# Latent attention: keys' rotary, output block, gate's turn copy and one turned copy in other places of the order

### Which function is being tuned?

```python
q = _rope((x @ Wqa @ Wqb).reshape(b, s, H, D))
kv = (x @ Wkva @ Wkvb).reshape(b, s, KVH, D, 2)
k, v = _rope(kv[..., 0]), kv[..., 1]           # each repeated over 4 heads
scores = jnp.einsum('bqhd,bkhd->bhqk', q, k) * scale
scores = jnp.where(causal[None, None], -jnp.inf, scores)
w = jax.nn.softmax(scores, axis=-1)
out = jnp.einsum('bhqk,bkhd->bqhd', w, v).reshape(b, s, E)
return out @ Wout + bout
# then: gate_logits = layernorm(x) @ Wg + bg; top_k(gate_logits, 2)
```

### What was edited?

It alters four places in the order of three engines; no operation is added or taken away. On PE, the `Wout` matmuls of `c` in part 1 go behind the turns of groups 0 and 1. On ACT, the copy of the gate's turned features `xnG` in part 0 goes behind the exps of group 0. On DVE, in part 1, the copy of group 1's turned tile and the residual addition of `c` go ahead of `choose_rows`; and in part 2 the keys' rotary product goes between the maximum of group 2 and that of group 3.

```diff
--- before.py
+++ after.py
@@ -1509,16 +1509,6 @@
                             ln_turn_out(pe, LN_C + s, high)
                         if live(1):
                             values(a, 0, 0)
-                        if live(2):
-                            pe.wait_ge(c_nrm.sem, c_nrm.after(c))
-                            if live(0):
-                                pe.wait_ge(ln_out.sem, ln_out.after(LN_C + s))
-                            elif live(1):
-                                pe.wait_ge(cv_ev.sem, cv_ev.after(a))
-                            for t in range(NT):
-                                y = low[:, t * P:(t + 1) * P]
-                                mm = pe.matmul(y, con[:, t * P:(t + 1) * P], wout[:, :], start=True, stop=True)
-                            mm.then_inc(c_y.sem, 1)
                     if m == 2:
                         if live(0):
                             pe.wait_ge(lat_ev.sem, lat_ev.after(s))
@@ -1534,8 +1524,18 @@
                             mm.then_inc(c_pq.sem, 1)
                     if live(1):
                         turns(a, m, s - 3 if live(3) else None, (0, 1))
-                        if m:
-                            values(a, m - 1, 1)
+                    if m == 1 and live(2):
+                        pe.wait_ge(c_nrm.sem, c_nrm.after(c))
+                        if live(0):
+                            pe.wait_ge(ln_out.sem, ln_out.after(LN_C + s))
+                        elif live(1):
+                            pe.wait_ge(cv_ev.sem, cv_ev.after(a))
+                        for t in range(NT):
+                            y = low[:, t * P:(t + 1) * P]
+                            mm = pe.matmul(y, con[:, t * P:(t + 1) * P], wout[:, :], start=True, stop=True)
+                        mm.then_inc(c_y.sem, 1)
+                    if m and live(1):
+                        values(a, m - 1, 1)
                     if m == 0 and live(1):
                         if live(0):
                             pe.wait_ge(ln_tok.sem, ln_tok.after(LN_C + s))
@@ -1557,10 +1557,6 @@
                 a = s - 1
                 for m in range(NQ):
                     t, j0, nh, nk = QUADS[m]
-                    if m == 0 and live(3):
-                        act.wait_ge(g_back.sem, g_back.after(s - 3))
-                        act.wait_ge(d_lmm.sem, d_lmm.after(s - 4))
-                        act.activation(xnG, bank[2][:, 0:SEQ], ACT.Copy).then_inc(g_out.sem, 1)
                     if m == 2 and live(0):
                         act.wait_ge(lat_mm.sem, lat_mm.after(s))
                         act.wait_ge(c_pq.sem, c_pq.after(s - 1))
@@ -1583,6 +1579,10 @@
                                 ins = act.activation(cp[:, r, hh * n:(hh + 1) * n], bank[4 + r][:, hh * n:(hh + 1) * n],
                                                      ACT.Exp, bias=cnb[:, r, hh:hh + 1])
                             ins.then_inc(c_exp.sem, 1)
+                        if r == 0 and m == 0 and live(3):
+                            act.wait_ge(g_back.sem, g_back.after(s - 3))
+                            act.wait_ge(d_lmm.sem, d_lmm.after(s - 4))
+                            act.activation(xnG, bank[2][:, 0:SEQ], ACT.Copy).then_inc(g_out.sem, 1)
                         if r == 0 and m == 0 and live(0):
                             ln_keep(act, LN_C + s, bank[0][:, 0:SEQ], acc[:, seq_cols(s)])
                         if r == 0 and m == 1 and live(0):
@@ -1614,6 +1614,15 @@
                 dve.wait_ge(c_nrm.sem, c_nrm.after(a, 1))
                 dve.tensor_tensor(con, bank[1][:, 0:SEQ], crd, ALU.mult).then_inc(c_nrm.sem, 1)
 
+            def turn_keys(s):
+                dve.wait_ge(c_pk.sem, c_pk.after(s))
+                dve.wait_ge(c_ck.sem, c_ck.after(s - 1))
+                dve.tensor_tensor(ct[:, 1, :], bank[0][:, :], rope, ALU.mult).then_inc(c_mk.sem, 1)
+
+            def keep_turned(a, m, r):
+                dve.wait_ge(c_pt.sem, c_pt.after(NG * a + KVH * m + r))
+                dve.tensor_copy(cpT[(NQ * a + m) % 2][r], bank[3][:, :]).then_inc(c_ptd.sem, 1)
+
             dve.tensor_scalar(run, cst("region"), ident[:, 0:1], None, ALU.mult)
             for s, par, live in pairs():
                 a, c = s - 1, s - 2
@@ -1629,6 +1638,10 @@
                                               ALU.max, negate=True).then_inc(c_max.sem, 1)
                             if m == 0 and r == 1 and live(4):
                                 choose_place(dve, s - 4)
+                            if m == 2 and r == 2 and live(0):
+                                turn_keys(s)
+                    elif m == 2 and live(0):
+                        turn_keys(s)
                     elif m == 0 and live(4):
                         choose_place(dve, s - 4)
                     if m == 0:
@@ -1638,17 +1651,15 @@
                         choose_bias(dve, s - 3)
                     elif m == 1 and live(4):
                         dve.sem_inc(d_ch.sem, LOGIT)
+                    if m == 1 and live(1):
+                        keep_turned(a, 1, 1)
+                    if m == 1 and live(2):
+                        dve.wait_ge(c_y.sem, c_y.after(c))
+                        dve.tensor_tensor(acc[:, seq_cols(c)], bank[0][:, 0:SEQ], acc[:, seq_cols(c)], ALU.add).then_inc(c_res.sem, 1)
                     if m == 1 and live(4):
                         choose_rows(dve, s - 4, par)
                     elif m == 1 and live(3):
                         dve.sem_inc(d_ch.sem, ROWS_END - ROWS)
-                    if m == 1 and live(2):
-                        dve.wait_ge(c_y.sem, c_y.after(c))
-                        dve.tensor_tensor(acc[:, seq_cols(c)], bank[0][:, 0:SEQ], acc[:, seq_cols(c)], ALU.add).then_inc(c_res.sem, 1)
-                    if m == 2 and live(0):
-                        dve.wait_ge(c_pk.sem, c_pk.after(s))
-                        dve.wait_ge(c_ck.sem, c_ck.after(s - 1))
-                        dve.tensor_tensor(ct[:, 1, :], bank[0][:, :], rope, ALU.mult).then_inc(c_mk.sem, 1)
                     if m == 2 and live(3):
                         choose_member(dve, s - 3)
                     if m == 2 and live(0):
@@ -1656,9 +1667,8 @@
                         dve.wait_ge(c_cq.sem, c_cq.after(s - 1))
                         dve.tensor_tensor(ct[:, 0, :], bank[0][:, :], rope, ALU.mult).then_inc(c_mq.sem, 1)
                     if live(1):
-                        for r in (1, 3):
-                            dve.wait_ge(c_pt.sem, c_pt.after(NG * a + KVH * m + r))
-                            dve.tensor_copy(cpT[(NQ * a + m) % 2][r], bank[3][:, :]).then_inc(c_ptd.sem, 1)
+                        for r in (1, 3)[m == 1:]:
+                            keep_turned(a, m, r)
                             if m == 0 and r == 1 and live(2):
                                 normalise_values(c)
                     elif m == 0 and live(2):
```

### What did one profiled run look like?

One profiled execution on the slowest core, in us unless ns is written; L12 is line 12 of the kernel. 1 busy time (PEld: TensorE's weight loads), 2 busy tenths in 40 slices (PEclk: granted clock), 3 DMA queues, 4 the chain that ended last, 5 costly groups with the idle time before them and its releaser, 6 DMA issues. The chain is left out here.

```text
span 2121.3 us, 64857 instructions
## 1 busy us (share of the span) xinstructions
PE 1999.5 (94%) x21611; PEld 1396.1 (66%) x21611; DVE 1535.7 (72%) x3516; ACT 1692.7 (80%) x4279; POOL 1455.7 (69%) x1662
## 2 busy tenths in 40 slices
PE   5899999999999999999999999999999998989696
PEld 3566666666666666666666666666666665656486
DVE  7777777777777777777777777777777764788654
ACT  3688888888888888888888888989898985555355
POOL 5777777777777777777777777777777762244343
PEclk9899999999999999999999999999999999999888
DMA  4222232322232222332223232223534242000023
GB/s 111 51 61 63 47 95 58 74 47 64 64 84 63 63 48 62 82 71 60 61 51 88 66 69 53 58 64 84 127 86 98 56 101 84 2 12 12 14 62 107
DMA packets 191396, 138.95 MB, mean 66 GB/s; under 512 B 47758, under 2 KB 183636, under 8 KB 191172
## 3 DMA queue, kind: packets, MB, share of 16 engines
q1 hardware_dynamic: 189028, 133.09, 26.4%
q0 software_dynamic: 2272, 4.72, 0.7%
HBM read 28.36 MB, written 14.96 MB: 20 GB/s over the span
## 5 line engine op out<-in xcount | busy, mean ns | idle before, releaser
L977 ACT ACTIVATE pr<-bank,mx 128x64 f32<-128x64 f32 x1536 | 336.9, 348 | 0.3 <-DVE mx L1080 0.2
L1162 POOL TENSOR_TENSOR qr<-t 128x512 f32<-128x512 f32 x192 | 245.8, 1280 | 119.7 <-DVE t L1060 119.6
L1059 DVE TENSOR_TENSOR t<-bank,rot_t 128x512 f32<-128x512 f32 x384 | 262.9, 685 | 88.5 <-PE bank L814 85.6
L1150 POOL TENSOR_TENSOR qr<-qr,rn 128x512 f32<-128x512 f32 x192 | 200.6, 1045 | 173.1 <-DVE rn L1031 173.1
L1060 DVE TENSOR_TENSOR t<-bank,rot_t 128x512 f32<-128x512 f32 x384 | 261.2, 680 | 0.0
L1165 POOL TENSOR_TENSOR kr<-t 128x512 f32<-128x512 f32 x192 | 245.7, 1280 | 0.4 <-DVE t L1060 0.4
L1168 POOL TENSOR_TENSOR sqh<-sq 128x512 f32<-128x512 f32 x192 | 245.9, 1281 | 0.0
L939 ACT ACTIVATE sq<-bank 128x512 f32<-128x512 f32 x192 | 114.4, 596 | 158.5 <-DVE t L1060 158.3
L985 ACT ACTIVATE kBD<-bank 64x512 f32<-64x512 f32 x384 | 229.0, 596 | 3.1 <-PE bank L532 0.8
L814 PE MATMUL bank<-wqkv,xs 128*128 128x512 f32 x384 | 208.2, 624 | 10.3 <-issue 3.5
L865 PE MATMUL bank<-kBD,qT 128*32 128x128 f32 x6144 | 207.5, 276 | 0.4 <-ACT bank L919 0.3
(11 more groups left out here) (267 smaller groups left out, 4385.3 us busy)
## 6 DMA issues: line engine op xcount, KB each, us to landing
vBD<-vS SPq DMA_DIRECT2D x1152, 64.0 KB, 2.0
vBD<-vS SPq DMA_DIRECT2D x576, 32.0 KB, 1.8
wqkv<-in_L_ffn_Wqkv_dram SPq DMA_DIRECT2D x12, 768.0 KB, 6.5
rows<-const SPq DMA_DIRECT2D x4, 2244.0 KB, 11.1
wo<-in_L_ffn_Wo_dram SPq DMA_DIRECT2D x12, 256.0 KB, 2.9
t<-rows SPq DMA_DIRECT2D x39, 66.0 KB, 1.8
vBD<-in_L_ffn_W_dram SPq DMA_DIRECT2D x1, 2048.0 KB, 8.7
vBD<-in_L_ffn_W_dram SPq DMA_DIRECT2D x8, 256.0 KB, 7.2
```

Source lines behind the costliest of these rows:

```text
L977: ins = act.activation(pr[:, slot % 2, hd, :], bank[5][:, hd * 64:(hd + 1) * 64], ACT.Exp, bias=mx[:, slot % 2, hd:hd + 1])
L1059: dve.tensor_tensor(t1[:, m], src, tab[:, 0, :].unsqueeze(1).broadcast_to([P, HH, DH]), ALU.mult)
L1150: pool.tensor_tensor(x, x, rn[:, slot, half * HH:(half + 1) * HH].unsqueeze(2).broadcast_to([P, HH, DH]), ALU.mult).then_inc(norm.sem, 1)
L1162: pool.tensor_tensor(qr[:, slot].rearrange("p (h d) -> p h d", d=DH), t1[:, 0], t2[:, 0], ALU.add).then_inc(q_add.sem, 1)
```

### How fast was the old version?

| | value |
| --- | --- |
| time before, median of 3 runs | 2127.33 us (2122.64 to 2128.2) |
| the profiled execution's own time | 2123.11 us |
| its span in the trace | 2121.3 us |
| busy share of PE, DVE, ACT, POOL over the span | 94%, 72%, 80%, 69% |
| the keys' rotary product (L1651), 7 times | first at 1803.1 us, last at 1962.6 us |
| ACT's copy of the turned features (L1563), 8 times | first at 1835.6 us, last at 2007.7 us |

### What was predicted before the run?

In eight latent-attention steps no engine is full; a step is a loop of short waits between PE, ACT and DVE. Gains of 3.6, 3 and about 1 us sum to 7.6, taken as 6.5: 2120.8 us, range 2116 to 2126.5.

### What happened to the run time?

The kernel needs nearly the same time, 0.44% less.

The changed kernel takes 2117.23 us (median of 6 runs, 2113.55 to 2120.23) against 2126.76 us for the kernel before on the same chip: a ratio of 0.9956, 95% interval 0.9943 to 0.9970, so 9.5 us less, with 6.4 to 12.1 us inside the interval. The profiled execution took 2117.03 us; its span is 2113.9 us.

The account below looks back on a forecast made before the run.

Parts of the forecast that it names:

- Part 0: Part 0 of the latent attention: exps of group 0 ahead of the gate's copy, 0.6 us in six steps, 3.6 us.
- Part 1: Part 1: group 3's turn loses its 0.80 us wait; 0.6 us in four steps, half in two others, 3 us.
- Part 2: Part 2: earlier rotary product takes most of 0.78 us off PE, but pays only in two steps without gate, about 1 us.
- DVE's sum is unchanged: Part 2: DVE works without a gap through the gate's choice to the copy the next turn needs, so gated steps gain nothing.
- The way to the other side: POOL's late sends delay the keys' rotary and next scores, 2 us in four steps, about 2130 us; slower by over 0.3%: 0.07.
- some of it will meet another wait: Whole kernel: of the summed 7.6 us some meets another wait, so 6.5 us is taken.

### Why was the prediction right, and where it was off?

The kernel was forecast 6.5 us faster, at 2120.8 us, and is 9.5 us faster, at 2117.2 us. The main cause: in most steps of the latent attention ACT's exps no longer wait for the gate's copy, a turn on PE no longer waits for a copy behind DVE's row block, and two small DVE operations are no longer held by POOL. So the time from the first to the last score matmul ("the stretch") fell from 202.3 to 191.0 us; some 2 us of these 11.3 are lost again in the gate's last steps. Direction, time and range held, the time near the range's lower end; one term was too small because a step of the argument was wrong.

*Part 0: ACT starts its exps before the gate's copy, 3.6 us.* Right: it brought 3.95 us, and with this copy alone put back ahead of the exps it was gone (part 0 then 0.3 us longer than before) and the kernel took 2120.7 us. The size was 0.75 us in the four full steps where 0.6 was counted, and 0.37 and 0.54 us in the two others.

*Part 1: group 1's copy no longer waits for the row block, 3 us.* Right: 3.98 us, 0.75 us in each full step, nearly all of the 0.80 us wait; with the order of part 1 put back on PE and DVE all of it was gone. Of the time that the copy stood behind, the last 0.34 us were the residual addition and not the row block. The term counted 0.6 us in a full step, and half gains in two others; those came as 0.93 us in step 8 and nothing in step 3. Whether copy, residual addition or output matmuls matter most was not tried apart.

*Part 2: the earlier keys' product is worth 1 us, since "DVE's sum is unchanged" and the next turn waits for DVE.* This is the step that failed. The first two steps, without a gate, gave 0.59 us each, 1.2 us, as counted; the five others, counted at nothing, gave 2.2 us. The chain was read rightly, DVE does set the end of part 2; but its sum did change. Before, two tiny operations of the gate's choice, a difference (L1375) and a cast (L1379), ran into POOL's addition and masking of the keys, and took 0.65 and 0.68 us instead of 0.16 and 0.17. The keys' product one maximum earlier starts POOL earlier against them: with this place and the gate's copy moved, but part 1 as before, they took 0.16 and 0.56 us, and part 2 was 0.59 us shorter in every step, 4.14 us in all. That POOL is the reason was shown, for the cast, by adding a wait: with POOL's masking held until DVE's choice was done, the cast fell to 0.17 us and part 2 by another 1.35 us over the steps. With the full change both are short, because the rows are sent later and POOL comes to the keys after them.

*The way to the other side: POOL sends late and gets late to the keys.* Half right, and this is why part 2 brought 3.35 us and not 4.14: in step 5 POOL begins the keys' addition 2.0 us after their product is there, and from step 4 on the next step's scores wait 0.34 to 0.69 us for POOL's addition of the queries. The gain of part 2 is then 0.07 us in step 4 and 0.42 us in steps 5 and 6. It never ate what part 1 gained.

*About 1 us was taken off the sum, since "some of it will meet another wait".* The order gave back nearer 2 us, and behind the last scores. The gate's table starts 35.4 us behind them instead of 33.6, because DVE's row block of the first step without scores begins 1.9 us later behind them, and the gate's rows are sent later with it. About 0.8 us of this is the end of the row block before, which DVE still has to do when the last scores start; 0.8 us is its wait for the output matmuls, as the residual addition now stands ahead of the row block, and 0.3 us that addition. With part 1 put back and POOL's masking held the table started at 33.6 us again. With the extra matmuls on TensorE the loss was 2.4 us.

A second loss is the clock's and not the order's. After the waits of those steps TensorE is granted 1.2 GHz. In the profiled execution of the changed kernel it stayed there through the gate's table, whose 32 bias matmuls took 7.19 us against 4.53 before, and so the two spans differ by 7.4 us only, where the medians differ by 9.5 us. With extra matmuls in those waits they took 3.83 and 3.90 us; the changed kernel then took 2113.9 us and the kernel before 2123.5 us, 9.6 us apart. So the extra matmuls bring both kernels about the same, 3.4 and 4.1 us, and the 9.5 us do not come from the clock of those waits.

What part 1 alone is worth in the total stays open. With it put back the kernel took 2117.9 us, only 0.6 us more than with the full change, although its stretch is 4.2 us longer. About 1.9 us of these 4.2 are what the order of part 1 gives back behind the last scores, so about 2.3 us would be left (an estimate from these rows). By the rows the rest is the clock's: the end behind the table took 107.1 us in the changed kernel and 103.8 us with part 1 back, but with part 1 back the last matmuls with the values ran at 1.2 GHz, which cost 1.6 us. With the extra matmuls the two kernels are 2.9 us apart, and the same 1.6 us are in that number.

### What carries over to other kernels?

When an engine's chain sets the pace, look at its smallest operations: one of 2 elements that takes as long as one of 512 may be waiting inside, and the row of an engine that ends at the same instant names the suspect. A wait added on that engine tests it. A change of order on one engine shifts what its neighbours run at the same time, so "the sum of its work is unchanged" has to be checked against who shares its memory path. And where the end of a kernel falls into a stage with a slow clock, compare variants by the starts of the same instructions in the trace as well as by the total: here a stretch that was 4.2 us longer showed as 0.6 us in the total, partly by the clock and partly because work had only moved behind the stretch.

### What did the runs show of the hardware?

A DVE operation between tiles in SBUF, the on-chip memory, can be held until a POOL operation beside it ends: in the kernel before, 0.16 became 0.65 us, and 0.17 became 0.68 us, each ending within 0.03 us of POOL's. It also happens elsewhere in the step: in the changed kernel the pairs of L1330 that met POOL's second masking, in steps 4 to 7, covered 0.98 to 1.33 us instead of 0.59. The Trainium skill, in "SBUF — State Buffer", section "Who interferes with whom", says that DVE's second pair of ports is shared with GpSimd under an exclusive lock, that a DVE instruction with two SBUF inputs contends with a GpSimd instruction that reads SBUF, and that copies, casts and tensor_scalar can contend too, if their operands meet the conditions of a mode that uses both pairs. By that rule L1375 (two SBUF inputs), L1379 (a cast) and L1330 (tensor_scalar) are among those that can be held, and the traces agree: these three stretched, while DVE's copy out of PSUM at 1904.10 us in the changed kernel kept its 0.68 us beside POOL's masking (1904.28 to 1905.32 us).

TensorE's clock stayed at 0.50 of full speed from 2010 to 2020 us in the changed kernel although matmuls filled the first 5 us of that, and stood at 0.84 over the 5 us of the kernel before in which most of the same bias matmuls ran. Which of the two a variant gets goes with 3 to 4 us between the table and the end, and changed from one variant to the next in no order that these runs explain. Executions of one and the same kernel differ too: 12 of the kernel before on one chip took from 2122.54 us, at a mean granted clock of 0.982, to 2133.30 us, at 0.977. A single trace is one draw from that spread.
